# Two state-space scans: elementwise steps moved to GpSimd, its tiles shifted by two columns, and inputs of the two-way scan spread over three engines

**Profile.** One profiled execution on the slowest core, in us unless ns is written; L12 is line 12 of the kernel. 1 busy time (PEld: TensorE's weight loads), 2 busy tenths in 40 slices (PEclk: granted clock), 3 DMA queues, 4 the chain that ended last, 5 costly groups with the idle time before them and its releaser, 6 DMA issues. The chain is left out here.

```text
span 10187.9 us, 146443 instructions
## 1 busy us (share of the span) xinstructions
PE 9232.4 (91%) x51396; PEld 4770.3 (47%) x51396; DVE 8216.2 (81%) x6150; ACT 7986.1 (78%) x14637; POOL 5614.9 (55%) x2852
## 2 busy tenths in 40 slices
PE   9999999999988888888888999988899998888885
PEld 6767767767633333333433444433333333333332
DVE  7858858768589999999999511149999999999997
ACT  5646646646488999999999655569999999999995
POOL 0000000000089999999999300038888888888885
PEclk9999999999989999999999999999999999999997
DMA  0000000000055655555555200025555656556566
GB/s 39 0 1 0 0 1 0 0 0 0 3 170 190 191 189 186 196 191 193 188 193 196 84 8 8 8 91 193 195 199 193 199 195 201 192 194 201 193 197 225
DMA packets 338542, 1249.78 MB, mean 123 GB/s; under 512 B 39280, under 2 KB 39408, under 8 KB 334448
## 3 DMA queue, kind: packets, MB, share of 16 engines
q1 hardware_dynamic: 338032, 1243.13, 36.9%
HBM read 1144.41 MB, written 56.62 MB: 118 GB/s over the span
## 5 line engine op out<-in xcount | busy, mean ns | idle before, releaser
L1943 POOL TENSOR_TENSOR l_ring<-l_h,l_ring 128x1024 f32<-128x1024 f32 x1024 | 2095.1, 2058 | 517.7 <-DVE l_h L2022 516.3
L2022 DVE TENSOR_TENSOR_SCAN l_h<-l_ring,l_h,l_ps 128x1024 f32<-128x1024 f32 x960 | 2200.0, 2333 | 13.7 <-PE l_ps L1606 0.7
L1014 POOL TENSOR_TENSOR l_hc<-l_h,l_hc 128x1024 f32<-128x1024 f32 x1024 | 2027.9, 2000 | 165.4 <-DVE l_h L1128 144.2
L1128 DVE TENSOR_TENSOR_SCAN l_h<-l_decay,l_h,l_ps 128x1024 f32<-128x1024 f32 x768 | 1746.8, 2329 | 11.8 <-PE l_ps L716 5.0
L116 POOL COPY l_qm<-l_q 128x128 f32 x128 | 82.8, 648 | 2577.4 <-PE l_ps L188 2181.1
L900 ACT ACTIVATE l_xt<-l_duT,l_BT 128x128 f32<-128x128 f32 x4096 | 1247.3, 389 | 40.7 <-PE l_ps L716 40.2
L1831 ACT ACTIVATE l_xt<-l_duT,l_BT 128x128 f32<-128x128 f32 x4096 | 1246.8, 389 | 0.0
L1623 PE MATMUL l_ps<-l_ring,w_sb 64*64 64x512 f32 x8192 | 1170.1, 642 | 1.0 <-PE l_ps L1623 0.4
L733 PE MATMUL l_ps<-l_hc,w_sb 64*64 64x512 f32 x8192 | 1134.3, 624 | 0.6 <-PE l_ps L733 0.4
L212 PE MATMUL l_ps<-l_attnT,l_vT 128*128 128x128 f32 x8192 | 1096.5, 277 | 1.3 <-ACT l_attnT L283 1.3
L212 PEld LDWEIGHTS l_ps<-l_attnT,l_vT 128*128 128x128 f32 x8192 | 1014.8, 192 | 138.0 <-issue 114.7
(11 more groups left out here) (238 smaller groups left out, 15173.8 us busy)
## 6 DMA issues: line engine op xcount, KB each, us to landing
l_hc<-l_rows_dram SPq DMA_DIRECT2D x1024, 512.0 KB, 4.7
l_ring<-l_rows_dram SPq DMA_DIRECT2D x1024, 512.0 KB, 4.9
l_crossed<-l_delta SPq DMA_DIRECT2D x160, 256.0 KB, 3.8
l_gate_dram<-l_gate SPq DMA_DIRECT2D x32, 512.0 KB, 6.6
l_recon_dram<-l_recon SPq DMA_DIRECT2D x32, 512.0 KB, 6.4
l_gate<-l_gate_dram SPq DMA_DIRECT2D x32, 512.0 KB, 5.5
l_xw<-x_dram SPq DMA_DIRECT2D x30, 513.5 KB, 6.2
x_dram<-x SPq DMA_DIRECT2D x16, 512.0 KB, 2.6
```

The costliest lines, as they stand in the source:

```text
L1014: nc.gpsimd.tensor_tensor(hc[:, unit % CS, :], h[:, unit % HS, window(unit)][:, along(K)], hc[:, unit % CS, :], ALU.mult).then_inc(hc_done, 1)
L1128: nc.vector.tensor_tensor_scan(h[:, unit % HS, window(unit)][:, along(K)], decay[:, unit % DS, :], odd_in if odd else even_in, before, ALU ...
L1943: nc.gpsimd.tensor_tensor(hc[:, unit % CS, :], h[:, unit % HS, window(unit)][:, along], hc[:, unit % CS, :], ALU.mult).then_inc(hc_done, 1)
L2022: nc.vector.tensor_tensor_scan(h[:, unit % HS, window(unit)][:, into], decay[:, unit % DS, order], x_now[:, order], before, ALU.mult, ALU. ...
```

**Old kernel.**

- profiled execution, its own time: 10189.69 us
- span of the profile: 10187.9 us
- busy: PE, DVE, ACT, POOL: 9232.4 (91%), 8216.2 (81%), 7986.1 (78%), 5614.9 (55%) us
- L1128 scans (part of those of the one-way scan): x768, mean 2329 ns
- L2022 scans (part of those of the two-way scan): x960, mean 2333 ns
- L1831 scaled blocks of odd inputs, ACT, two-way scan: x4096, busy 1246.8 us, mean 389 ns of one (they overlap)

**Computes.**

```python
# layer 1
u = (u0 - mu) * rsqrt(var + 1e-5) * gamma + beta
delta = softplus((u @ W_dt + b_dt)[..., :8] @ W_dtr + b_dtr)
deltaA = exp(delta[..., None] * A)              # A = -exp(A_log)
dBu = delta[..., None] * B_ssm[:, :, None, :] * u[..., None]
h = associative_scan(deltaA, dBu)               # h_t = deltaA_t * h_(t-1) + dBu_t
y = einsum('bldn,bln->bld', h, C_ssm) + u * D_param
out = x + (y + conv * silu(conv)) @ W_out
# layer 3, forward and on the flipped sequence, 256 channels in two halves
delta = softplus(dt @ Wdt.T + bdt)
dA = exp(delta * A); dBu = delta * Bm * u
h = dA * h + dBu; y = sum_n(h * C) + u * D
y = (y * silu(z)) @ Wout.T
# then the two directions added, group norm, silu, residual
```

**Change tried.** In both scans the tiles `delta`, `yg` and `z1` begin two columns later in their storage. ScalarE reads the projection of delta twice from PSUM, for the absolute value and for the ReLU. In the one-way scan the Newton step of the norm goes from VectorE to GpSimd, 13 instead of 14 odd inputs are made by GpSimd, the sets of turned pairs are others, and some pieces sit one or two pairs earlier or later. In the two-way scan the sum of ReLU and logarithm goes from VectorE to GpSimd; of 8 even inputs in a segment one (forward) or two (backward) are turned by ScalarE and TensorE instead of VectorE; two of the odd inputs are made by GpSimd; and `gating` comes at pair 6 instead of 2.

```diff
-TURNED = (1, 2, 3, 5, 7, 8, 9, 11, 15, 18, 25, 26, 29, 31)
-MADE = (0, 1, 3, 5, 8, 9, 13, 14, 15, 18, 19, 21, 29, 31)
+TURNED = (1, 2, 3, 5, 7, 9, 11, 13, 20, 23, 24, 28, 29, 31)
+MADE = (0, 1, 3, 5, 9, 11, 12, 17, 19, 20, 24, 29, 30)
...
-        delta = sb("delta", [128, 2, CH])
+        delta = sb("delta", [128, 2, CH + 4])[:, :, 2:CH + 2]
-        yg = sb("yg", [128, CH])
+        yg = sb("yg", [128, CH + 4])[:, 2:CH + 2]
-        z1, z2 = sb("z1", [128, CH]), sb("z2", [128, CH])
+        z1, z2 = sb("z1", [128, CH + 4])[:, 2:CH + 2], sb("z2", [128, CH])
...
             def delta_copy(K, p, j):
                 act.wait_ge(delta_mm, 2 * K + j + 1)
-                nc.scalar.activation(delta[:, p, half(j)], prep_ps, ACT.Identity,
+                if j == 0:
+                    act.wait_ge(rows_stored, 16 * K + 16)
+                nc.scalar.activation(z1[:, half(j)], prep_ps, ACT.Abs, bias=wt("dtr_b"))
+                nc.scalar.activation(delta[:, p, half(j)], prep_ps, ACT.Relu,
                                      bias=wt("dtr_b")).then_inc(delta_out, 1)
...
+            def newton(K):
+                pool.wait_ge(root_ready, K + 1)
+                nc.gpsimd.tensor_tensor(tmp[:], var[:], root[:], ALU.mult)
+                pool.drain()
+                nc.gpsimd.tensor_tensor(tmp[:], tmp[:], root[:], ALU.mult)
+                pool.drain()
+                nc.gpsimd.tensor_scalar(tmp[:], tmp[:], -0.5, 1.5, ALU.mult, ALU.add)
+                pool.drain()
+                nc.gpsimd.tensor_tensor(rstd[:], root[:], tmp[:], ALU.mult).then_inc(var_rstd, 1)
...
+                    if K + 1 < NCH and k == 7:
+                        newton(K + 1)
                     product(2 * P)
                     product(2 * P + 1)
...
+TURNED3 = {True: (6,), False: (3, 6)}
+MADE3 = {True: (2, 6), False: (2, 6)}
...
-        BT = sb("BT", [128, 2, BLK, S3 // 2])
+        BT = sb("BT", [128, 2, BLK, S3])
...
                     if P + 1 < NS * PAIRS:
-                        broadcast_B(P + 1)
+                        if turned(P + 1):
+                            turn_back(P + 1, 0)
+                        else:
+                            broadcast_B(P + 1)
...
                     if P + 1 < NS * PAIRS:
+                        if turned(P + 1):
+                            turned_input(P + 1, 0)
                         decays(2 * P + 2)
-                        odd_input(P + 1)
+                        if not made(P + 1):
+                            turned_input(P + 1, 1)
                         decays(2 * P + 3)
...
+                def soft_max(T):
+                    pool.wait_ge(exp_ln, 3 * T + 3)
+                    nc.gpsimd.tensor_tensor(delta[:, T % 2, :], delta[:, T % 2, :], z2[:], ALU.add).then_inc(max_ready, 1)
...
+                def odd_input(P):
...
+                    n = halves_before(P, 1)
+                    at_least(pool, xt_mm, n + 2 - XS)
+                    into = xt[:, n % XS:n % XS + 2, :].rearrange("p s (t d) -> p (s t) d", d=128)
+                    at = S3 // 2 + r
+                    nc.gpsimd.tensor_tensor(into, duT[:, S % 2, :, :],
+                                            BT[:, K % 2, :, at:at + 1].broadcast_to([128, BLK, 128]),
+                                            ALU.mult).then_inc(xt_made, 1)
...
-                    if r == 2 and S:
+                    if r == 6 and S:
                         gating(S - 1)
...
-                def soft_max(T):
-                    dve.wait_ge(exp_ln, 3 * T + 3)
-                    own = delta[:, T % 2, :]
-                    nc.vector.scalar_tensor_tensor(out=own, in0=own, scalar=0.0, in1=z2[:], op0=ALU.max,
-                                                   op1=ALU.add).then_inc(max_ready, 1)
...
-                    if P + 1 < NS * PAIRS:
+                    if P + 1 < NS * PAIRS and not turned(P + 1):
                         even_input(P + 1)
```

More of the change, by code:

```diff
@@ L5 @@
 from contextlib import ExitStack
+import itertools
 import numpy as _np
@@ L766, in _ @@
                     if K + 1 < NCH:
-                        if k in (2, 3):
-                            prep_u(K + 1, k - 2)
-                        if k == 7:
+                        if k in (1, 2):
+                            prep_u(K + 1, k - 1)
+                        if k == 5:
                             prep_var(K + 1)
@@ L845, in delta_copy, with soft_exp @@
                 act.wait_ge(delta_mm, 2 * K + j + 1)
-                nc.scalar.activation(delta[:, p, half(j)], prep_ps, ACT.Identity,
+                if j == 0:
+                    act.wait_ge(rows_stored, 16 * K + 16)
+                nc.scalar.activation(z1[:, half(j)], prep_ps, ACT.Abs, bias=wt("dtr_b"))
+                nc.scalar.activation(delta[:, p, half(j)], prep_ps, ACT.Relu,
                                      bias=wt("dtr_b")).then_inc(delta_out, 1)
-            def soft_exp(K, p):
+            def soft_exp(K):
                 act.wait_ge(delta_out, 2 * K + 2)
-                act.wait_ge(rows_stored, 16 * K + 16)
-                nc.scalar.activation(z1[:], delta[:, p, :], ACT.Abs)
-                act.drain()
                 nc.scalar.activation(z1[:], z1[:], ACT.Exp, scale=-1.0).then_inc(exp_ln, 1)
-                nc.scalar.activation(delta[:, p, :], delta[:, p, :], ACT.Relu)
             def soft_log(K):
@@ L921, in _ @@
                 delta_copy(0, 0, j)
-            soft_exp(0, 0)
+            soft_exp(0)
             soft_log(0)
@@ L948, in _ @@
                             u_copy(K + 1, 1 - p, k - 2)
-                        if k == 7:
+                        if k == 6:
                             roots(K + 1)
@@ L963, in _ @@
                         if k == 18:
-                            soft_exp(K + 1, 1 - p)
+                            soft_exp(K + 1)
                         if k == 19:
@@ L1028, in _ @@
             squares(0, 0)
+            newton(0)
             split_rest(0)
@@ L1043, in _ @@
                         odd_input(P + 1, p if k + 1 < PAIRS else 1 - p)
+                    if K + 1 < NCH and k == 7:
+                        newton(K + 1)
                     product(2 * P)
                     product(2 * P + 1)
-                    if k == 3 and K:
+                    if k == 4 and K:
                         add_conv(K - 1)
                     if K + 1 < NCH:
-                        if k == 4:
+                        if k == 3:
                             squares(K + 1, 1 - p)
@@ L1069, in rstds @@
                 nc.vector.tensor_scalar(var[:], prep_ps[:, 0:BLK], 1.0 / C, 1e-5, ALU.mult, ALU.add).then_inc(var_rstd, 1)
[L1071 to L1079, removed]
             def scale_u(K, p, j):
@@ L1140, in _ @@
             rstds(0)
-            newton(0)
             for j in range(2):
@@ L1165, in _ @@
                     if K + 1 < NCH:
-                        if k == 7:
+                        if k == 5:
                             rstds(K + 1)
-                            newton(K + 1)
                         if k in (8, 9):
@@ L1336 @@
 GROUP = 32
-ODD_AT = DT_AT + R3
-C_AT = ODD_AT + S3 // 2
+ODD_AT = S3 // 2
+C_AT = S3
+TURNED3 = {True: (6,), False: (3, 6)}
+MADE3 = {True: (2, 6), False: (2, 6)}
 L3_WEIGHTS = [("u_w", DI), ("z_w", DI), ("bc_w", TI * 128), ("dtr_w", DI), ("out_w", DI), ("ident", C),
@@ L1383, in two_way_scan_layer @@
         duT = sb("duT", [128, 2, BLK, 128])
-        BT = sb("BT", [128, 2, BLK, S3 // 2])
+        BT = sb("BT", [128, 2, BLK, S3])
         stack = sb("stack", [PARTS * SEL, 2, CH], BF16)
-        z1, z2, z3 = (sb(f"z{i}", [128, CH]) for i in (1, 2, 3))
-        yg = sb("yg", [128, 3, CH])
+        z1 = sb("z1", [128, CH + 4])[:, 2:CH + 2]
+        z2, z3 = sb("z2", [128, CH]), sb("z3", [128, CH])
+        yg = sb("yg", [128, 3, CH + 4])[:, :, 2:CH + 2]
         rest = sb("rest", [128, CH])
@@ L1398, in two_way_scan_layer @@
         even_in, odd_in, y_sum = flat(0), flat(2), flat(4)
-        odd_bank = lambda hf: ps[:, 2 + hf, :]
+        state_bank = lambda odd, hf: ps[:, 2 * odd + hf, :]
         U, V = ps[:, 6, :], ps[:, 7, :]
@@ L1410, in two_way_scan_layer @@
         du_ready = sem("du_ready"); duT_mm = sem("duT_mm"); duT_out = sem("duT_out")
-        b_mm = sem("b_mm"); inp_done = sem("inp_done"); xt_ready = sem("xt_ready"); xt_mm = sem("xt_mm")
+        b_mm = sem("b_mm"); inp_done = sem("inp_done"); xt_ready = sem("xt_ready"); xt_made = sem("xt_made"); xt_mm = sem("xt_mm")
         decay_ready = sem("decay_ready"); scan_done = sem("scan_done")
@@ L1429, in two_way_scan_layer, with turned, made, halves_before @@
         in_time = lambda K: forward(K) == (K % 2 == 0)
+        def turned(P):
+            return P % PAIRS in TURNED3[forward(P // PAIRS // TI)]
+        def made(P):
+            return P % PAIRS in MADE3[forward(P // PAIRS // TI)]
+        turned_before = [0, *itertools.accumulate(int(turned(P)) for P in range(NS * PAIRS))]
```

(85 more changed lines are left out.)

**Predicted.** Both scans were taken as bound by VectorE, with little room beside it on the other engines. 70 us from the one-way scan and 125 us from the two-way scan, together 195 us, gave 9990 us, range 9930 to 10070.

**Outcome.** Run time went down by 1.7%.

The changed kernel takes 10008.47 us (median of 4 runs, 10005.5 to 10018.13) against 10184.06 us before (4 runs): ratio 0.9827, 95% interval 0.9815 to 0.9839, so 176 us faster. The gain is not spread as forecast. The trace gives the first and the last start of the scans. This view of the changed kernel has, for each line, its instructions with shortest, median and longest duration, then first and last start.

The account below looks back on a forecast made before the run.

Parts of the forecast that it names:

- 70 us in the one-way scan: One-way scan: VectorE loses the Newton step, 4.5 us gained a chunk, times 16.
- 125 us in the two-way scan: Two-way scan: 1.5 us a segment gained forward and 2.4 backward, times 32 each.
- ScalarE's limit: Two-way scan: ScalarE, with one odd input fewer forward (2.4 us), comes to about 48.4 us a segment in both directions.
- 1.2 us of slack: Two-way scan: three nearly equal engines give about 49.6 us a segment, against 48.4 for ScalarE.
- the largest relief: Two-way scan: VectorE loses the 3.06 us sum and one or two even inputs of 1.21 us, coming to about 45.5.
- 4.5 of the 7 us: One-way scan: the part taken as gain of the Newton step's 7 us a chunk on VectorE, waits included.
- the next limit: One-way scan: GpSimd, at about 171 us a chunk, limits after VectorE loses the Newton step.
- the feared slow side: GpSimd pays 2 us per tiny Newton operation, waits for the root; shift saves nothing; about 10230 us; slower 0.05.

Follow-up runs that it names:

- the repaired kernel: The changed kernel with the next chunk's first projection in the one-way scan issued at pairs 2 and 3 again instead of 1 and 2: 9897.21 us.

**Why the total was right and both of its terms were wrong.**

The forecast was 9990 us, from 70 us in the one-way scan and 125 us in the two-way scan. 10008.5 us were measured, but the one-way scan became 22 us slower and the two-way scan 187 us faster. Two errors, 92 us too much and 62 us too little, nearly cancelled. That the total came so close was luck.

**Main cause of the gain.** In the two-way scan ScalarE (594 of 600 us forward) and VectorE (585 backward) were the limit, and the change took work from VectorE and, forward, from ScalarE and gave it to GpSimd, which could carry it in time because its tiles now begin two columns off. From first to last scan the stage fell from 3312.3 to 3125.0 us. With the shift undone and all else kept, the stage took 3292.9 us and the kernel 10200.6, as slow as before. The shift alone in the old kernel gave 47 us in that stage. The shift and the redistribution need each other: with the load and without the shift, GpSimd's sums hold up an input that it makes, and VectorE's scans waited 193.9 us of 2900 for such inputs where they waited 82.3 with the shift. ScalarE's second read of PSUM and the later gating were not tried alone.

**Shift.** That a GpSimd sum falls from 2.37 to 2.00 us was right to the hundredth. Its worth was taken as 0.37 us on each of four operations. Measured, undoing it costs 2.6 us a segment, more than its five sums: of 168 us lost in the stage, 112 show, in 2900 us of it, as longer waits of VectorE for inputs that came late. Also missed was that the sum on VectorE gets shorter with it, from 3.06 to 2.14 us in the old kernel and to 1.93 us where the changed kernel had this sum on VectorE, as it then begins later in a GpSimd product.

**ScalarE's limit.** 48.4 us a segment was forecast for ScalarE in both directions, and 1.2 us of slack were added. Forward the period came to 48.2 us with ScalarE busy 597.7 of 600 us, so without slack; backward it came to 49.1. GpSimd, forecast at 48.3 us a segment, came to 46.8 forward (582.7 us busy, 12.46 segments). The slack was the error of this term: 2.9 us a segment were gained on average (187.3 / 64) where 1.5 and 2.4 were forecast (from 51.0 and 52.1 to 49.6 is 1.4 and 2.5, with the same sum). With all the inputs given back to their old engines the kernel took 10095.7 us, and ScalarE was busy 598.5 of 600 us forward. So forward the spread of inputs is what matters. Backward, where VectorE was the limit, either relief was enough: a segment took 48.9 us without the spread and 48.3 without the move of the sum, where the kernel before took 52.3 (241 GpSimd operations in 600 us, 21 a segment) and the changed one 49.1.

**The sum of ReLU and logarithm.** Its move from VectorE was counted as the largest relief, 3.06 us a segment. With the shift kept and this sum put back on VectorE, the kernel took 9989.7 us, no slower than the changed one: VectorE's scans then waited 6.4 us of 2900 for turned inputs instead of 82.3. In the trace before, this sum began while GpSimd was at a product, ended 1.08 us after the product had ended, and two products then took 4.93 us where two others took 3.96. The Trainium skill, page "SBUF — State Buffer", section "Who interferes with whom", says that a VectorE instruction with two inputs in SBUF and a GpSimd instruction that reads SBUF share a read port, and that the later one waits in full. The trace agrees: VectorE's sum took 3.06 us where it takes 1.22 with no GpSimd operation running, and the product behind it came 0.97 us late.

**The one-way scan: the step that failed.** A chunk was to get shorter by 4.5 of the 7 us that the Newton step cost VectorE ("I take 4.5 of the 7 us"), as GpSimd would become the next limit at about 171 us a chunk. That looked at busy times and took for granted that the moved pieces would find their inputs. The first projection of the next chunk was put one pair earlier on TensorE, while ScalarE's copy of its first half, which frees the bank for the second, stayed where it was. TensorE, in order, waited up to 5.4 us there in each chunk, and VectorE stood still, 6.5 us in the place looked at, about as long as the Newton step had taken. With that projection put back by one pair the kernel took 9897.2 us, and the one-way scan 2776.6, which is 96 us less than in the kernel before. So the 70 us were there to be had, and more. GpSimd was no limit either: busy 573.8 of 600 us there, it had an estimated 166 us of work in a chunk of 173.5 us (2776.6 / 16).

**The Newton step.** 7 us a chunk was read rightly in the old schedule, though not 1.83 us for each operation (1.83, 1.76, 1.70 and 0.52 us, and waits of 1.3 us, mostly for the root). Put back on VectorE in the repaired kernel it cost 63 us, about 4 us a chunk, since the root was now ready in time and two of the four operations met no GpSimd operation and were short. On GpSimd the operations took 0.2 us each and waited for nothing, so the feared slow side did not come.

**Range.** The change was named faster with 0.91 and the time lay inside 9930 to 10070; the range held by the sum, not by its parts, so it says little for the working.

**What to carry to other kernels.**

When pieces of work are moved on an engine that works in order, check for each one that what it waits for was moved too: one projection moved without its copy cost 111 us here, more than the 96 us that the rest of the change gained in that scan. When engines are balanced within a few per cent, parts of a change can't be priced one by one, as the shift was worth 47 us alone in the two-way scan and 168 with the rest. An engine that is not the limit on average can still make one input too late, so look at when it comes to the piece that others wait for. Take stage times from first and last starts before believing a total that came out right.

**What the runs showed of the hardware.**

- A GpSimd operation with two fp32 inputs of 128x1024 took 2.37 us when both began at the first column of their tiles and 2.00 us when one began two columns later, on average in each of the ten places where it was changed. Squaring one tile (both inputs the same) took 1.90 us. Why the columns matter, no run here shows. The Trainium skill, page "GPSIMD Engine Reference", section "Elementwise — side-by-side cycle accounting", gives about 2.6 cycles an element as the floor for two inputs, an estimate of 2.2 us from that page's 1.2 GHz; the 2.00 us measured lies below it, and the measurement decides.
- VectorE's sum of two tiles took 1.22 us with no GpSimd operation running. When it began during one, it ended about 1.08 us after that one ended, in all 56 segments from 6900 to 9800 us of the kernel before, and so took 3.06 us there. With the shift it began later in a product and took 2.14 us on average.
- A VectorE operation on 8 columns took 0.17 us before the scan had begun, and 1.7 to 1.9 us when it began within 0.3 us of the start of a GpSimd operation of 1.9 or 2.0 us, mostly ending with it. On GpSimd it took 0.21 us.
